# A quarter of the feed-forward rows through TensorE in fp32, with work moved between engines and new orders

**Profile.** One profiled execution on the slowest core, in us unless ns is written; L12 is line 12 of the kernel. 1 busy time (PEld: TensorE's weight loads), 2 busy tenths in 40 slices (PEclk: granted clock), 3 DMA queues, 4 the chain that ended last, 5 costly groups with the idle time before them and its releaser, 6 DMA issues.

```text
span 178.6 us, 3840 instructions
## 1 busy us (share of the span) xinstructions
PE 156.2 (87%) x1388; PEld 107.2 (60%) x1388; DVE 161.1 (90%) x296; ACT 136.1 (76%) x271; POOL 89.8 (50%) x111
## 2 busy tenths in 40 slices
PE   7999486988998999999999999997979697999740
PEld 2454242554644555667875579767767585898630
DVE  1589999869999979999999999999999999998973
ACT  3744795897787789999899998695599696799700
POOL 8227755046314284073995485644966156230542
PEclk9999999999999999999999999999999999999997
DMA  5999460060510880202580100000400100011203
GB/s 173 245 327 402 165 147 4 2 148 2 95 51 4 205 208 6 59 4 45 117 194 18 43 6 0 4 0 0 176 0 4 59 0 0 4 76 44 109 17 121
DMA packets 17989, 14.65 MB, mean 82 GB/s; under 512 B 12656, under 2 KB 13616, under 8 KB 17712
## 3 DMA queue, kind: packets, MB, share of 16 engines
q1 hardware_dynamic: 17424, 13.87, 27.2%
q10 hardware_dynamic: 544, 0.50, 0.8%
HBM read 9.52 MB, written 2.10 MB: 65 GB/s over the span
## 4 chain that ended last, share of the span: by engine, by line
DVE 41%; PE 35%; issue 12%; ACT 4%; DMA 3%; POOL 2%; DVEq 1%; POOLq 0%; SPq 0%
PE banks L582 10%; PE banks L566 7%; DVE state L1675 5%; PE banks L490 4%; DVE stats L1649 4%; PE banks L523 4%; DVE rot L1599 3%; DVE hid_lo L1733 3%; DMA probs<-biases_dram 3%; DVE rope_b L1585 3%; DVE banks L1592 2%; PE banks L462 2%; PE banks L500 2%; PE banks L509 2%; ACT probs L947 2%
## 5 line engine op out<-in xcount | busy, mean ns | idle before, releaser
L947 ACT ACTIVATE probs<-banks 128x1024 f32<-128x1024 f32 x32 | 32.1, 1024 | 7.0 <-PE banks L469 4.9
L566 PE MATMUL banks<-x2hi,up_sb 128*128 128x256 f16 x128 | 29.1, 273 | 2.3 <-DVE x2lo L1726 2.2
L582 PE MATMUL banks<-dn_sb,hid_hi 128*128 128x256 bf16 x128 | 29.3, 272 | 2.2 <-DVE hid_lo L1733 2.0
L582 PE MATMUL banks<-dn_sb,hid_lo 128*128 128x256 bf16 x128 | 29.2, 273 | 0.0
L566 PE MATMUL banks<-x2lo,up_sb 128*128 128x256 f16 x128 | 29.1, 273 | 0.0
L407 PE MATMUL banks<-wqkv_sb,xT_sb 128*128 128x384 f32 x64 | 22.9, 501 | 2.3 <-ACT probs L947 2.3
L995 ACT ACTIVATE banks<-banks,ups_man 128x256 f32<-128x256 f32 x48 | 19.6, 453 | 3.2 <-PE banks L566 3.0
L1332 POOL TENSOR_TENSOR qn<-rot,rscale 128x640 f32<-128x640 f32 x7 | 10.9, 1555 | 19.2 <-DVE rscale L1570 15.4
L407 PEld LDWEIGHTS banks<-wqkv_sb,xT_sb 128*128 128x128 f32 x64 | 12.2, 196 | 11.0 <-ACT probs L947 3.9
L1675 DVE TENSOR_TENSOR_SCAN state<-dec_sb,ke 128x1032 f32<-128x1032 f32 x8 | 18.4, 2305 | 0.3 <-POOL ke L1353 0.2
L1325 POOL TENSOR_TENSOR rstd<-veps,half_neg 128x2 f32<-128x2 f32 x24 | 17.3, 724 | 1.4
(11 more groups left out here) (124 smaller groups left out, 364.5 us busy)
## 6 DMA issues: line engine op xcount, KB each, us to landing
x_sb<-x_dram SPq DMA_DIRECT2D x8, 256.0 KB, 3.8
ctxT_sb<-ctxT_dram SPq DMA_DIRECT2D x8, 256.0 KB, 3.1
out_dram<-outb SPq DMA_DIRECT2D x8, 256.0 KB, 2.0
xT_sb<-xT_dram SPq DMA_DIRECT2D x7, 256.0 KB, 4.9
up_f<-up_dram SPq DMA_DIRECT2D x1, 1024.0 KB, 6.4
dn_f<-down_dram SPq DMA_DIRECT2D x1, 1024.0 KB, 8.4
wqkv_sb<-wqkv_dram ACTq DMA_DIRECT2D x2, 192.0 KB, 3.2
xT_sb<-xT_dram SPq DMA_DIRECT2D x2, 128.0 KB, 2.9
```

What stands on the lines that cost most here:

```text
L566: mm = nc.tensor.matmul(banks[:, UP[p][n], s * T * S:(s + 1) * T * S], up_sb[:, c, j * 128:(j + 1) * 128], part[:, c, :, :].rearrange("p t ...
L582: mm = nc.tensor.matmul(banks[:, DN[p], t * D:(t + 1) * D], part[:, j, t * S:(t + 1) * S], dn_sb[:, j, :], start=(j == 0 and t == 0 and m ...
L947: nc.scalar.activation(probs[:, (T * p + t) % PROBS_N, 2 * h:2 * h + 2].rearrange("p n j s -> p n (j s)"), banks[:, b:b + 2], ACT.Exp).the ...
```

**Starting point.**

| | before |
|---|---|
| time, median of 3 | 180.86 us |
| time of the profiled execution | 180.35 us |
| span of the profile | 178.6 us |
| TensorE (PE) busy | 156.2 us (87%) |
| VectorE (DVE) busy | 161.1 us (90%) |
| ScalarE (ACT) busy | 136.1 us (76%) |
| GpSimd (POOL) busy | 89.8 us (50%) |
| mean granted TensorE clock | 0.994 |

**Reference program.**

```python
h   = relu(x2 @ sign(up_weight).T * up_scale)       # 256 -> 1024
o   = (h @ sign(down_weight).T) * down_scale * output_scale   # 1024 -> 256
out = layernorm(x2 + o)
```

**Change tried.** Part 2 of the hidden rows of every pair (`WHOLE = (2,)`) is no longer split: `ffn_down` takes relu's fp32 rows from SBUF and fp32 down weights, 4 matmuls instead of 8, and the `high_bits` and `low_bits` of that part are gone. The split of the output bias goes from VectorE to GpSimd, the scaling of the down weights from VectorE to ScalarE. The tables of engines and of PSUM banks are new, and so are the orders of all engines' lists.

```diff
-            qn_done="GGGGGVGG",
-            hi_done="GGGAAAGA",
-            stack_done="AAAAAVVA",
-            kv_done="VGGVGVGG",
-            newt_done="GVVGGGGV",
-            guess_done="VVGGVVVG",
-            lo2_done="GGGVGGVG",
-            r3_done="GGGVVVGV")
+            hi_done="GAGGGAGA",
+            lo_done="VGGGVGGV",
+            stack_done="AVAVAVAV",
+            kv_done="VGVVVVGG",
+            newt_done="GVGGGGVG",
+            guess_done="VGGGGGGV",
+            r3_done="GVGVVVVV")
...
+        WHOLE = (2,)
-        FIRST = 2
+        FIRST = 6
...
         def hidden(p, n):
 
+            if n in WHOLE:
+                return hid[:, p % HID_N]
...
+        def down_of(j):
+
+            return dn_f[:, j] if j // 2 in WHOLE else dn_sb[:, j]
...
             def ffn_down(p, n):
 
-                done(pe, f"hi{n}_done", p)
-                done(pe, f"lo{n}_done", p)
+                if n in WHOLE:
+                    done(pe, "hid_done", p, 2 * n + 2)
+                else:
+                    done(pe, f"hi{n}_done", p)
+                    done(pe, f"lo{n}_done", p)
...
-                for j in (2 * n, 2 * n + 1):
+                for s in range(2):
+                    j = 2 * n + s
                     for t in range(T):
-                        for m, part in enumerate((hid_hi, hid_lo)):
-                            mm = nc.tensor.matmul(banks[:, DN[p], t * D:(t + 1) * D], part[:, j, t * S:(t + 1) * S],
-                                                  dn_sb[:, j, :], start=(j == 0 and t == 0 and m == 0),
-                                                  stop=(j == NJ - 1 and t == T - 1 and m == 1))
+                        parts = [hidden(p, n)[:, s]] if n in WHOLE else [hid_hi[:, j], hid_lo[:, j]]
+                        for m, part in enumerate(parts):
+                            mm = nc.tensor.matmul(banks[:, DN[p], t * D:(t + 1) * D], part[:, t * S:(t + 1) * S],
+                                                  down_of(j), start=(j == 0 and t == 0 and m == 0),
+                                                  stop=(j == NJ - 1 and t == T - 1 and m == len(parts) - 1))
...
+            def down_weights():                                   (ScalarE)
+
+                act.wait_ge(dn_signs, 1)
+                act.wait_ge(small_ready, SMALL)
+                for j in range(NJ):
+                    nc.scalar.activation(down_of(j), dn_f[:, j], ACT.Copy, scale=ups_pow[:, j:j + 1]).then_inc(dn_ready, 1)
...
+            def split_out_biases():                               (GpSimd)
+
+                pool.wait_ge(bias_out_in, 16)
+                rows_of, rest, to = bias_in[:, E:E + D], bias_rest[:, E:E + D], bias_rows[:, E:E + D]
+                nc.gpsimd.tensor_copy(to, rows_of).then_inc(bias_out_ready, 1)
...
-            def split_out_biases():                               (VectorE)
-
-                split(E, E + D, bias_out_in, bias_out_ready)
...
-            def down_weights():                                   (VectorE)
...
-            def scale_heads(p):                                   (VectorE)
...
+            def low_heads(p):                                     (VectorE)
```

More of the change, by code:

```diff
@@ L363, in _ @@
             head_rows(3)
+            load_x(2)
+            head_rows(4)
             load_x(3)
-            head_rows(4)
-            load_ctx(1)
-            load_ctx(2)
             head_rows(5)
             load_x(4)
-            done(sp, "r1_done", 2)
-            load_x(5)
+            load_ctx(2)
             done(sp, "kv_done", 1)
             load_ctx(3)
+            load_x(5)
+            done(sp, "r1_done", 3)
+            load_x(6)
             head_rows(6)
+            head_rows(7)
             load_ctx(4)
[L376 to L379, removed]
             done(sp, "kv_done", 3)
             load_ctx(5)
+            done(sp, "kv_done", 4)
+            load_ctx(6)
+            load_x(7)
             store(0)
-            load_ctx(6)
             load_ctx(7)
@@ L613, in from_scores @@
                 project(4)
+                done(pe, "probs_done", 0)
+                products(0, 0)
                 done(pe, "rot_done", 3)
-                done(pe, "probs_done", 0, 3)
                 if guarded:
@@ L618, in from_scores @@
                 scores(1, 0, guarded)
-                done(pe, "probs_done", 0)
-                products(0, 0)
                 products(0, 1)
+                attention_to_tokens(0, 0)
                 done(pe, "probs_done", 1, 1)
                 project(5)
-                attention_to_tokens(0, 0)
                 attention_to_tokens(0, 1)
@@ L670, in from_scores @@
                 scores(4, 0, guarded)
-                products(3, 1)
-                attention_to_tokens(3, 0)
+                done(pe, "r1_done", 2)
+                products(3, 0)
                 done(pe, "probs_done", 4, 1)
                 mixed_to_tokens(0)
-                attention_to_tokens(3, 1)
+                products(3, 1)
                 done(pe, "z_done", 0)
@@ L688, in from_scores @@
                 scores(5, 0, guarded)
-                done(pe, "ek_done", 1)
+                done(pe, "rot_done", 7)
+                project_out(3)
+                attention_to_tokens(4, 0)
                 x2_to_channels(0)
                 products(4, 1)
-                done(pe, "probs_done", 5, 1)
+                done(pe, "r1_done", 3)
                 x1_to_channels(2)
-                attention_to_tokens(4, 0)
+                done(pe, "probs_done", 5, 2)
+                scores(5, 1, guarded)
                 attention_to_tokens(4, 1)
+                done(pe, "ek_done", 2)
                 ffn_up(0, 0)
-                done(pe, "r1_done", 3)
                 ffn_up(0, 1)
[L699 to L702, removed]
+                done(pe, "probs_done", 5, 3)
+                products(5, 0)
+                done(pe, "probs_done", 5)
                 ffn_up(0, 2)
                 attention_to_channels(4)
-                done(pe, "probs_done", 5, 3)
-                products(5, 0)
+                ffn_up(0, 3)
                 products(5, 1)
-                ffn_up(0, 3)
-                attention_to_tokens(5, 0)
+                project_out(4)
                 ffn_down(0, 0)
-                attention_to_tokens(5, 1)
-                project_out(4)
                 done(pe, "hid_done", 0, 6)
@@ L733, in from_scores @@
                 done(pe, "probs_done", 6)
+                products(6, 0)
+                done(pe, "r1_done", 5)
+                x1_to_channels(4)
+                done(pe, "ek_done", 3)
+                done(pe, "o3_done", 0)
                 if guarded:
@@ L736, in from_scores @@
                 scores(7, 0, guarded)
-                x1_to_channels(4)
                 ffn_up(1, 0)
+                done(pe, "ek_done", 4)
+                ffn_up(1, 1)
                 done(pe, "probs_done", 7, 1)
[L740 to L743, removed]
+                ffn_up(1, 2)
+                products(6, 1)
+                ffn_up(1, 3)
+                attention_to_tokens(6, 0)
+                products(7, 0)
+                done(pe, "lo0_done", 1)
                 x2_to_channels(2)
[L745 to L748, removed]
                 done(pe, "hid_done", 1, 6)
                 ffn_down(1, 0)
-                products(7, 0)
-                attention_to_tokens(6, 0)
                 attention_to_tokens(6, 1)
                 ffn_up(2, 0)
+                done(pe, "att_done", 6, 1)
+                ffn_up(2, 1)
+                done(pe, "lo1_done", 1)
+                attention_to_channels(6)
                 ffn_down(1, 1)
-                ffn_up(2, 1)
-                done(pe, "lo3_done", 1)
-                attention_to_channels(6)
                 ffn_down(1, 2)
                 ffn_down(1, 3)
-                done(pe, "lo0_done", 2)
                 mixed_to_tokens(3)
@@ L770, in from_scores @@
                 x1_to_channels(5)
-                attention_to_tokens(7, 0)
                 done(pe, "probs_done", 7, 3)
                 ffn_down(2, 0)
+                ffn_up(2, 3)
+                attention_to_tokens(7, 0)
+                done(pe, "ek_done", 5)
+                mixed_to_tokens(4)
                 products(7, 1)
                 ffn_down(2, 1)
-                ffn_up(2, 3)
+                x2_to_channels(3)
                 attention_to_tokens(7, 1)
-                x2_to_channels(3)
-                mixed_to_tokens(4)
+                ffn_down(2, 2)
                 attention_to_channels(7)
-                ffn_down(2, 2)
                 ffn_down(2, 3)
@@ L799, in from_scores @@
                 x1_to_channels(7)
+                done(pe, "hid_done", 3, 6)
                 ffn_up(4, 0)
+                ffn_up(4, 1)
                 done(pe, "ek_done", 7)
-                ffn_up(4, 1)
                 ffn_up(4, 2)
                 ffn_down(3, 1)
-                ffn_down(3, 2)
                 done(pe, "lo3_done", 3)
@@ L808, in from_scores @@
```

(204 more changed lines are left out.)

318 lines of the change are left out of this document (133 added, 185 removed).

**Effect.** Run time went up by 1.0%.

| | before | after |
|---|---|---|
| time, median | 180.76 us (4 runs, 180.26 to 181.03) | 182.56 us (4 runs, 181.68 to 183.42) |
| ratio | | 1.0105, 95% interval 1.0065 to 1.0145 |
| time of the profiled execution | 180.35 us | 181.81 us |
| span of the profile | 178.6 us | 180.0 us |
| TensorE (PE) busy | 156.2 us | 161.4 us |

The kernel became 1.0% slower.

A forecast was written before the change was run, and what follows sets the result against it. TensorE and VectorE were taken to share the bound. Longer parts (+4.5 us), less about 3 us before 60 us and 0.8 us from shorter waits, gave net +0.7 us: 181.6 us, range 177.5 to 185.0 us.

The forecast's parts named there:

- TensorE goes to about 163 us busy, 6.9 us more: ffn_down: part 2 in fp32 costs TensorE 0.86 us more per pair, its busy time rising from 156.2 to about 163 us.
- VectorE ends near 157 us: VectorE's busy time: it loses bias split (2.9 us) and down weights (2.2 us); other moves about cancel, leaving near 157 us.
- About five or six of the eight longer parts reach the end, +4.5 us: Pairs 0 to 2 and the last three: TensorE sets the pace there, so about five or six longer parts add 4.5 us.
- The rest of the parts hides in TensorE's waits around 140 us: Around 140 us: the remaining longer parts of ffn_down fit into TensorE's waits and add no time.
- Shorter waits for low halves give back about 0.8 us: At the end of the kernel: shorter waits for low halves save about 0.8 us.
- About 3 us come off the path before 60 us: Before 60 us, where biases and weights stood on VectorE: moving them away takes about 3 us off the path.
- The start, some 3 us sooner: Before 60 us: with the bias split and down weights off VectorE, about 3 us come off the path.
- the two savings that the prediction counted on: About 3 us off the path before 60 us, and about 0.8 us from shorter waits for low halves at the end.
- Net +0.7 us, 181.6 us: Whole kernel: longer parts less the savings leave 0.7 us more, 181.6 us; chance of slower 0.41.
- The other side, TensorE nearly without gaps: 20 to 170 us: lighter VectorE and new orders leave TensorE 3 to 4 us idle, not 12; about 178.5 us.

**Why the time went up, and where the prediction was right and wrong.**

**The main cause** is TensorE's extra time in the feed-forward block. Part 2 of the hidden rows takes four fp32 matmuls of 128 x 256, 1.73 us, where it took eight in halves, 0.87 us: 0.86 us more for each of eight pairs. With this extra TensorE time alone in the old kernel (the eight half-precision matmuls of the part issued twice, nothing else changed) the time went from 180.63 to 185.57 us; with the fp32 part itself alone it went to 184.99 us. With only this extra time taken out of the new kernel, the ratio to the old kernel fell from 1.0105 to 0.9988. The Trainium skill, page FP8 and Floating Point Precision, section TensorE Precision Notes, says that true fp32 makes four passes through the array; the traces agree, an fp32 matmul taking 0.43 us (1.73 us for four) and a half-precision one 0.11 us (0.87 us for eight).

The clock probably has a part in the size. Two of the new kernel's four executions had mean granted clocks of 0.984 and 0.985 and took 183.3 and 183.4 us, which draws its median to 182.56 us. The other two, at 0.993 and 0.995, took 181.7 and 181.8 us, still about 1 us above the old kernel's 180.76 and above the longest of its four, 181.03.

Point by point:

- *TensorE goes to about 163 us busy, 6.9 us more.* The size for each pair was right: the single fp32 part in the chain after took 1.73 us. The busy time came to 161.4 us in the new kernel, 5.2 us more, and to 163.7 us with the fp32 part alone in the old one; in this last trace the mean clock between 20 and 40 us was 0.91, which lengthens TensorE's work there. Why the new kernel shows 1.6 us less than said stays open.
- *VectorE ends near 157 us.* It ended at 158.4 us, and one small scaling that took 1.8 us longer than before accounts for more than the difference.
- *About five or six of the eight longer parts reach the end, +4.5 us.* Right in size for the old orders: 4.9 us of the time reached the end there when it was added alone. Which pairs' parts these were isn't shown. In the new orders the same time is worth 2.1 us (from a ratio of 1.0105 to 0.9988), since VectorE becomes the bound again when it is taken out (37.61 of 40 us busy between 135 and 175 us). The term was too large for the kernel that was made.
- *The rest of the parts hides in TensorE's waits around 140 us.* Half right. Those waits, 2.8 us of the 20 us before 160 us, were filled (19.81 of 20 us busy after), and behind them TensorE ran without a gap to 170 us, so that the later parts moved the end.
- *Shorter waits for low halves give back about 0.8 us.* Of the right size at most: the fp32 part alone took 0.6 us less than the same TensorE time with the halves still made (184.99 against 185.57 us), which the intervals don't tell from nothing.
- *About 3 us come off the path before 60 us, because VectorE loses the split of the output bias and the down weights.* This is the step that failed. With the split on GpSimd and the down weights on ScalarE, and nothing else changed, VectorE did get 5.1 us lighter, but the old kernel took 181.4 against 180.06 us, ratio 1.0085, and the scan of the first pair started at 50.47 instead of 49.48 us. The split didn't leave the path, it only changed its engine: ScalarE's exponentials of the second pair wait for its end (27.96 us, on GpSimd), and VectorE waited 4.9 us in one piece for what ScalarE did behind them. The down weights then held ScalarE for 3.3 us at 42.8 us, ahead of copies that the attention chain needed. In the new kernel too they stand on the chain that ended last, on ScalarE (start us, length us, what):

```profile
41.78 1.58 ACT dn_sb L912 x4
43.36 0.80 ACT dn_f L912 x2
44.16 0.43 ACT dn_sb L912 x2
```

- *The start, some 3 us sooner.* The new kernel did reach the first scan 2.4 us sooner (47.12 against 49.48 us), though the two moves alone made it later. The new orders and engines are what is left to bring this, and the lead was lost by 94 us.
- *What stands against the extra time.* In place of the two savings that the prediction counted on stands one that it gave no term: the new table of engines, the banks and the orders. With the fp32 part and the two moves in the old orders the ratio is 1.0316, with all of the change 1.0105, a difference of about 3.8 us. Which of the three gives it was not tried.
- *Net +0.7 us, 181.6 us.* Measured 182.56 us, 1.8 us above the old kernel. That the forecast came this near is in part luck: the prediction had 4.5 us for TensorE's extra time, which is worth 2.1 us in the new kernel, and against it 3 us from two moves that gave nothing by themselves.
- *The other side, TensorE nearly without gaps, with 3 to 4 us idle between 20 and 170 us, and 178.5 us.* It was idle for 8.0 us there (12.3 us before). The new kernel did close TensorE's gaps from 140 to 170 us. They weren't closed between 20 and 80 us, where it was idle for 5.4 us (17.89, 18.26 and 18.50 of 20 us busy), and between 120 and 140 us (17.82).

**What to carry to other kernels.**

Halves for a matmul cost the other engines time, and fp32 costs TensorE time; price the exchange in the stretch where it runs, and ask which engine has gaps there after the change, not before it. Work taken off a full engine gains nothing where that engine next waits for another one, or where another one waits for that very work; it loses where the work goes to the engine that is waited for. In a kernel with hand-set lists the place of an addition counts: with part 2 split into halves again in the new kernel, for all eight pairs and at places chosen by hand, the time was 187.5 us at the least, and TensorE waited 8.1 us for low halves behind 135 us.

**What the runs showed of the hardware that was not expected.**

**A small operation of VectorE took 1.8 us longer beside GpSimd.** The scaling of 128 x 256 constants took 0.34 us in the old kernel, at 21.75 us, when GpSimd was idle. In the new one it took 2.18 us and stands on the chain that ended last. These are VectorE and then GpSimd in the new kernel, in order of time (start us, length us, engine, line, operation):

```profile
27.25 2.18 DVE L1523 TENSOR_SCALAR dsc_b<-dsc_b,osc_b 128x256 f32<-128x256 f32 x1
```

```profile
27.24 0.66 POOL L1301 TENSOR_TENSOR bias_rows<-probs,bias_rows 32x256 bf16<-32x256 f32 x1
27.87 1.40 POOL L1356 TENSOR_TENSOR stack<-qn,stack 128x640 f16<-128x640 f32 x1
```

GpSimd's two operations end at 29.27 us and VectorE's at 29.43 us. The first of the two is the bias split that the change put on GpSimd. The Trainium skill, page SBUF — State Buffer, section Who interferes with whom, names `tensor_scalar` among the operations that can take the port pair that the two engines share, as a lock and not as a split of bandwidth. The end of VectorE's operation 0.16 us behind GpSimd's agrees; no run here moved GpSimd's operations away and left the rest to show it.

**TensorE's granted clock fell to 0.50 early in some executions.** These are windows of the new kernel with its extra TensorE time taken out (eight half-precision matmuls for part 2 in place of the four in fp32). The columns are busy us of TensorE, its weight loads, VectorE, ScalarE and GpSimd, then granted clock, DMA share and GB/s:

```profile
21.00:22.00 1.00, 0.16 (x4) 0.12 (x8) 0.78 (x1) 1.00 (x3) 1.00 (x1) 1.00 0.00 0
...
24.00:25.00 1.00, 1.00 (x3) 0.61 (x2) 1.00 (x3) 1.00 (x3) 0.94 (x2) 0.50 1.20 213
25.00:26.00 1.00, 1.00 (x3) 0.44 (x3) 0.97 (x3) 1.00 (x2) 0.92 (x3) 0.54 1.10 209
26.00:27.00 1.00, 1.00 (x5) 0.51 (x4) 1.00 (x5) 0.81 (x1) 0.86 (x3) 1.00 0.47 168
```

The clock goes from 2.4 to 1.2 GHz behind a stretch with hardly any matmuls (0.16 us busy in the microsecond at 21 us) and comes back by 26 us. The profiled execution of the new kernel had a stretch as empty there (nothing from 21 to 22 us) and kept its full clock, so such a stretch doesn't bring the fall each time. What the fall costs shows between these two traces. Ahead of it VectorE's `rot` starts at 25.77 us in the trace with the fall and at 26.07 us in the other; the scan of the first pair starts at 48.38 and at 47.12 us. The lead of 0.3 us has become a lag of 1.3 us, 1.6 us lost.

That is also the distance of the two groups of executions of the new kernel: two with a mean clock of 0.993 and 0.995 took 181.7 and 181.8 us, and two with 0.984 and 0.985 took 183.3 and 183.4 us. That the second group had the same fall is likely by its mean clock, but those executions have no trace. The kernel with the extra time taken out is ordered by its clock too: 179.3 to 180.7 us at 0.987 to 0.989, 181.0 to 181.8 us at 0.981 and 0.982, 182.8 and 182.9 us at 0.975. The old kernel is not: 13 executions with mean clocks from 0.969 to 0.996 took 179.8 to 181.2 us, with 180.3 us and 181.1 us both above 0.993. Why it doesn't feel the lower clock was not tried.
